# z = Mx by seven products of 2 x 2 blocks instead of eight, with block sums on GpSimd, in a graph attention layer

## What was changed

In groups 1 to 15 (group 0 keeps the four chunks), M and xT are taken as 2 x 2 blocks of 256 x 256, and the four blocks of z come from seven block products, each of 12 matmuls with 256 columns (2 row tiles x 2 chunks x 3 pairs of high and low parts). Four of the products take a sum of blocks of xT, which GpSimd adds from the turned x (t_raw) and which are split like the rest (ScalarE the high part, GpSimd the low one: t_split); the sums of M's blocks are made once by VectorE. Products 1, 6, 7 and 4 add up in one bank, and ScalarE copies the bank out to SBUF after each of the first three; VectorE adds those copies to the banks of products 2, 5 and 3. The low parts of two blocks of z come from GpSimd and two from VectorE. VectorE turns the next x behind the softmax, before its last v part. The results of the residual addition now go back to x_sb, and y is gone. The first three groups have their own order on the engines; the list below leaves out most of theirs, which holds the same operations.

```diff
-        m_split = sb("m_split", [P, C, 2, D], F32R)
+        m_split = sb("m_split", [P, 8, H, 2, W], F32R)
         xT = sb("xT", [P, 2, C, 2, ROWS], F32R)
         zT = sb("zT", [P, C, 2, ROWS], F32R)
+        t_raw = sb("t_raw", [P, 4, H, W])
+        t_split = sb("t_split", [P, 4, H, 2, W], F32R)
+        parts = sb("parts", [P, 6, D])
...
+        Z_ORDER = (1, 2, 6, 5, 7, 4, 3)
+        T_ORDER = (1, 0, 2, 3)
+        A11, A21, A12, A22 = range(4)
+        LEFT = {1: A11, 2: A12, 4: A22, 5: 4, 6: 5, 7: 6, 3: 7}
+        RIGHT_SUM = {5: 0, 6: 1, 7: 2, 4: 3}
+        Z_BANK = {1: 0, 6: 0, 7: 0, 4: 0, 2: 1, 5: 2, 3: 2}
+        V_BANK = (1, 0, 2, 3)
+        FIRST_V_BANK = (0, 1, 2, 3)
...
             step(0, 0, 0, first=True)
-            with engine.Fori(0, (G - 2) // 2) as i:
-                step(2 * i + 1, i, 1)
-                step(2 * i + 2, i + 1, 0)
+            step(1, 0, 1, second=True)
+            step(2, 1, 0, third=True)
+            step(3, 1, 1)
+            with engine.Fori(0, (G - 6) // 2) as i:
+                step(2 * i + 4, i + 2, 0)
+                step(2 * i + 5, i + 2, 1)
+            step(G - 2, (G - 2) // 2, 0)
             step(G - 1, (G - 1) // 2, 1, last=True)
...
+            load_tiles(sp, range(C), 0, 0, x_tile0_loaded)
             for h in range(2):
                 sp.dma_start(wq_raw[:, h * H:(h + 1) * H], wq_rows[:, h * H:(h + 1) * H]).then_inc(wq_loaded[h], 16)
             for j in range(1, C):
                 load_quads(wk_quads[:, C * j:C * j + C], wk_cols[j], wk_loaded[j])
-            load_tiles(sp, range(C), 0, 0, x_tile0_loaded)
+            load_turned(0)
...
+            def right(k, slot, kk, t):
+                if k in RIGHT_SUM:
+                    return t_split[:, RIGHT_SUM[k], kk, t, :]
+                c = kk if k == 1 else H + kk
+                n = 1 if k == 3 else 0
+                return xT[:, slot, c, t, n * W:(n + 1) * W]
+            def z_product(g, slot, k):
+                if k in RIGHT_SUM:
+                    pe.wait_ge(t_low, 4 * (g - 1) + T_ORDER.index(RIGHT_SUM[k]) + 1)
+                for j in range(H):
+                    mm = split_product(product[Z_BANK[k]][:, j * W:(j + 1) * W],
+                                       lambda c, s: m_split[:, LEFT[k], c, s, j * P:(j + 1) * P],
+                                       lambda c, s: right(k, slot, c, s), chunks=range(H), starts=k in (1, 2, 5) and j == 0,
+                                       last=H - 1, goes_on=True)
+                mm.then_inc(z_done, 1)
+            def v_tile(slot, r, banks=V_BANK):
+                split_product(product[banks[r]][:], lambda c, s: xT[:, slot, c, s, r * P:(r + 1) * P],
                               lambda c, s: w_split[:, c, s, :]).then_inc(v_ready, 1)
-            def logits_of(g, slot):
-                pe.wait_ge(z_low, C * g + C)
+            def logits_of(g, slot, first=False):
                 for r in range(R):
+                    if first and r == 0:
+                        pe.wait_ge(first_z_low, C)
+                        pe.wait_ge(m_kept, H)
+                    elif not first and r % H == 0:
+                        pe.wait_ge(z_low, 2 * (g - 1) + r // H + 1)
+                        pe.wait_ge(z_low_pool, 2 * (g - 1) + r // H + 1)
...
-                for i in range(C):
...
-                    if not first and i in (1, 2):
-                        attend(g - 1, 2 * i - 2)
-                        attend(g - 1, 2 * i - 1)
+                pe.wait_ge(turned_low, halves_before(g) + 2)
+                pe.wait_ge(v_low, R if second else R * g - R + 2)
+                z_product(g, slot, 1)
+                z_product(g, slot, 2)
+                if second:
+                    pe.wait_ge(m_sums_low, H)
+                pe.wait_ge(z_kept, 3 * (g - 1) + 1)
+                z_product(g, slot, 6)
+                pe.wait_ge(v_low, R * g - R + 3)
+                z_product(g, slot, 5)
+                pe.wait_ge(z_kept, 3 * (g - 1) + 2)
+                z_product(g, slot, 7)
+                for r in (0, 1):
+                    attend(g - 1, r)
+                pe.wait_ge(z_kept, 3 * (g - 1) + 3)
+                z_product(g, slot, 4)
+                for r in (2, 3):
+                    attend(g - 1, r)
+                pe.wait_ge(z_added, 3 * (g - 1) + 2)
+                z_product(g, slot, 3)
                 if last:
                     end_of(g, slot)
...
-                for r in range(1 if first else R):
-                    pe.wait_ge(z_low, C * g + r + 1)
-                    v_tile(slot, r)
-                    if r == 0:
-                        logits_of(g, slot)
-                if first:
-                    pe.wait_ge(v_low, R)
+                pe.wait_ge(z_added, 3 * (g - 1) + 1)
+                v_tile(slot, 0)
+                logits_of(g, slot)
+                v_tile(slot, 1)
+                v_tile(slot, 2)
+                v_tile(slot, 3)
...
+            def keep(g, i, k):
+                act.wait_ge(z_done, z_place(k, g))
+                nc.scalar.copy(parts[:, i], product[0][:]).then_inc(z_kept, 1)
+            def added_part(g, i, J, n):
+                act.wait_ge(z_added, 3 * (g - 1) + i + 1)
+                nc.scalar.copy(z_block(HIGH, J, n), two_rows(parts[:, 3 + i])).then_inc(z_high, 1)
+            def z21_part(g):
+                act.wait_ge(z_done, z_place(4, g))
+                nc.scalar.copy(z_block(HIGH, 1, 0), two_rows(product[0][:])).then_inc(z_high, 1)
+            def first_z_part(i):
+                act.wait_ge(first_z_ready, i + 1)
+                nc.scalar.copy(zT[:, i, HIGH, :], product[i][:]).then_inc(first_z_high, 1)
+            def t_part(g, i):
+                act.wait_ge(t_added, 4 * (g - 1) + i + 1)
+                nc.scalar.copy(t_split[:, i, :, HIGH, :], t_raw[:, i]).then_inc(t_high, 1)
...
+            def step(g, half, slot, first=False, second=False, third=False, last=False):
+                def turn_part(h):
+                    turn_high(halves_before(g + 1) + h, h, h, xT[:, 1 - slot])
+                def t_parts(tiles):
+                    for i in tiles:
+                        t_part(g + 1, i)
+                if first:
+                    m_sums_part(0)
+                    first_z_part(0)
+                    m_sums_part(1)
+                    first_z_part(1)
+                    first_z_part(2)
+                    turn_part(0)
+                    turn_part(1)
+                    first_z_part(3)
+                    v_part(g, FIRST_TILES[3], 3)
+                    t_parts(T_ORDER[0:2])
+                    keep(g + 1, 0, 1)
+                    t_parts(T_ORDER[2:3])
+                else:
                     act.wait_ge(logits_ready, g)
                     act.wait_ge(v_ready, R * g)
-                for i in range(C):
-                    z_part(g, i)
-                    if not last and i in (1, 2):
-                        turn_high(halves_before(g + 1) + i - 1, i - 1, i - 1, xT[:, 1 - slot])
-                if not first:
-                    normalise(g - 1, 1 - slot)
...
+                    else:
+                        keep(g, 0, 1)
+                        if not last:
+                            turn_part(0)
+                            turn_part(1)
+                        keep(g, 1, 6)
+                        added_part(g, 0, 0, 0)
+                        keep(g, 2, 7)
+                        added_part(g, 1, 1, 1)
+                        z21_part(g)
+                        if not last:
+                            t_parts(T_ORDER[0:2])
+                        added_part(g, 2, 0, 1)
+                        if not last:
+                            t_parts(T_ORDER[2:4])
                     act.wait_ge(out_ready, R * g)
                     v_part(g, 0)
+                        normalise(g - 1, 1 - slot)
                     if not last:
                         v_part(g, 1)
...
                 act.wait_ge(shifted, g + 1)
                 nc.scalar.activation(logits[:], logits[:], ACT.Exp).then_inc(exp_ready, 1)
...
+                if first:
+                    t_parts(T_ORDER[3:4])
+                if second:
+                    v_part(g, 2)
                 if last:
                     v_part(g, 1)
                     v_part(g, 2)
                     v_end_part(0)
                     v_end_part(1)
-                elif not first:
+                elif not first and not second:
+                    v_part(g, 2)
                     v_part(g, 3)
...
+            def add_m(k):
+                near, far, sums = parts[:, k], m_banks[H + k], m_sums[k]
+                dve.wait_ge(m_kept, k + 1)
+                dve.wait_ge(m_ready, H + k + 1)
+                dve.wait_ge(wk_low, C)
+                nc.vector.tensor_tensor(sums[:, 0], near[:, W:D], far[:, W:D], ALU.add).then_inc(m_added, 1)
+                nc.vector.tensor_tensor(sums[:, 2], near[:, 0:W], near[:, W:D], ALU.subtract).then_inc(m_added, 1)
```

(248 more changed lines are left out.)

196 lines of the change are left out of this document (116 added, 80 removed).

## What the kernel has to compute

```python
output = jnp.einsum('bni,io->bno', feature, weight)
q = jnp.einsum('bni,io->bno', feature, wq)
k = jnp.einsum('bni,io->bno', feature, wk)
alpha = jnp.einsum('bno,bmo->bnm', q, k)
alpha = jnp.maximum(alpha, 0.0) * (graph != 0).astype(alpha.dtype)
alpha = jax.nn.softmax(alpha, axis=1)
gnn = jnp.einsum('bnm,bmo->bno', alpha, output)
x = _layernorm(x + gnn, axis=-1)      # feature is x, graph is adj
```

## Baseline

| | before |
|---|---|
| time, median of 3 runs | 485.03 us (484.88 to 487.13) |
| time of the profiled execution | 484.91 us |
| its span | 482.9 us |
| TensorE matmuls (PE), busy | 472.2 us (98%), 2335 instructions |
| TensorE weight loads (PEld), busy | 399.3 us (83%), beside the matmuls |
| VectorE (DVE), busy | 300.9 us (62%), 572 instructions |
| ScalarE (ACT), busy | 182.1 us (38%), 291 instructions |
| GpSimd (POOL), busy | 104.6 us (22%), 116 instructions |
| chain of waits that ended last | PE 94%, DVE 2%, DMA, ACT and issue 1% each |

### Its profile

How to read it: one execution, slowest core, us unless ns; L and a number is a source line. 1 busy time by engine, 2 the same in 40 slices (tenths; PEclk the granted TensorE clock), 3 DMA queues, 4 the chain that set the end, 5 groups by cost and what they waited for, 6 DMA issues and landing times.

```text
span 482.9 us, 6645 instructions
## 1 busy us (share of the span) xinstructions
PE 472.2 (98%) x2335; PEld 399.3 (83%) x2335; DVE 300.9 (62%) x572; ACT 182.1 (38%) x291; POOL 104.6 (22%) x116
## 2 busy tenths in 40 slices
PE   7999999999999999999999999999999999999994
PEld 5888788888888888888888888888888888888884
DVE  4665856657565665756567575656757565675656
ACT  4433343333433334343433434343343434334142
POOL 1103230503113050311305031130503113050013
PEclk9999999999999999999999999999999999999998
DMA  9997119081451808145190814609082450905022
GB/s 208 229 182 189 64 50 213 0 221 41 124 137 50 211 0 192 69 125 135 38 222 0 204 57 116 145 37 223 0 185 76 118 143 25 235 0 174 0 89 87
DMA packets 70873, 55.70 MB, mean 115 GB/s; under 512 B 18640, under 2 KB 53456, under 8 KB 70864
## 3 DMA queue, kind: packets, MB, share of 16 engines
q1 hardware_dynamic: 70416, 55.19, 45.6%
q10 hardware_dynamic: 448, 0.39, 0.3%
HBM read 38.80 MB, written 16.78 MB: 115 GB/s over the span
## 4 chain that ended last, share of the span: by engine, by line
PE 94%; DVE 2%; DMA 1%; ACT 1%; SPq 1%; issue 1%; POOL 0%; POOLq 0%; DVEq 0%; ACTq 0%
PE product L250 70%; PE raw_logits L269 9%; PE attended L303 9%; PE raw_logits L271 3%; PE raw_logits L250 1%; PE attended L250 1%; DMA x_quads<-in_x 1%; SPq L159 0%; DVE zT L529 0%; PE attended L288 0%; SPq L163 0%; DVE blocks L647 0%; DVE logits L616 0%; DVE halfT L517 0%; DVE zT L551 0%
## 5 line engine op out<-in xcount | busy, mean ns | idle before, releaser
L250 PE MATMUL product<-w_split,xT 128*128 128x512 f32 (+1 forms) x780 | 182.1, 388 | 1.7 <-DVE xT L524 1.4
L250 PE MATMUL product<-xT,m_split 128*128 128x512 f32 x768 | 181.7, 389 | 0.0
L250 PEld LDWEIGHTS product<-w_split,xT 128*128 128x128 f32 x780 | 143.7, 188 | 31.7 <-DVE xT L524 1.8
L250 PEld LDWEIGHTS product<-xT,m_split 128*128 128x128 f32 x768 | 144.1, 188 | 29.9
L775 POOL TENSOR_TENSOR xT<-halfT,xT 128x1024 fp32r<-128x1024 f32 x30 | 72.1, 2405 | 301.4 <-ACT xT L400 301.4
L551 DVE TENSOR_TENSOR v<-product,v 128x512 fp32r<-128x512 f32 x63 | 43.4, 689 | 89.6 <-ACT v L428 89.1
L424 ACT CAST zT<-product 128x512 fp32r<-128x512 f32 x64 | 37.6, 589 | 134.2 <-PE product L250 134.1
L551 DVE TENSOR_TENSOR zT<-product,zT 128x512 fp32r<-128x512 f32 x64 | 43.6, 681 | 59.0 <-ACT zT L424 58.9
L435 ACT ACTIVATE y<-y,shift,rstd 128x512 f32<-128x512 f32 x63 | 46.5, 805 | 47.1 <-POOL shift L793 47.1
L428 ACT CAST v<-product 128x512 fp32r<-128x512 f32 x63 | 36.7, 584 | 67.3 <-PE product L250 67.3
L269 PE MATMUL raw_logits<-xT,zT 128*128 128x256 f32 x256 | 60.1, 332 | 0.1
(11 more groups left out here) (64 smaller groups left out, 183.0 us busy)
## 6 DMA issues: line engine op xcount, KB each, us to landing
x_sb<-in_x SPq DMA_DIRECT2D x16, 1024.0 KB, 8.7
x_quads<-in_x SPq DMA_DIRECT2D x60, 256.0 KB, 6.3
out<-y SPq DMA_DIRECT2D x15, 1024.0 KB, 5.4
adj_sb<-in_adj SPq DMA_DIRECT2D x8, 256.0 KB, 4.4
y<-in_L_gnn_wk SPq DMA_DIRECT2D x16, 64.0 KB, 4.2
y<-in_L_gnn_wq SPq DMA_DIRECT2D x2, 512.0 KB, 5.1
out<-y SPq DMA_DIRECT2D x4, 256.0 KB, 2.0
x_sb<-in_L_gnn_weight SPq DMA_DIRECT2D x6, 128.0 KB, 4.4
```

Source lines behind the costliest of these rows:

```text
L250: mm = nc.tensor.matmul(bank, stationary(c, s), moving(c, t), start=(c == 0 and s == t), stop=(c == C - 1 and s == LOW))
```

## A guess before measuring

The prediction took TensorE to bound the steady part: 485.0 - 12.0 (z, 15 groups) + 1.5 (front and first groups) + 1.5 (0.1 us a group) = 476.0 us, between 471.5 and 482.5.

## On the chip

New time over old: 0.984, so faster.

| | before | after |
|---|---|---|
| time, median of the runs | 484.95 us (484.69 to 487.13, 4 runs) | 477.83 us (477.36 to 478.27, 4 runs) |
| ratio to before | | 0.984, 95% interval 0.981 to 0.987 |
| span of the profiled execution | 482.9 us | 475.6 us |

The account below looks back on a forecast made before the run.

Parts of the forecast that it names:

- TensorE bounds the steady part: Steady part: TensorE is busy for all of a 120.00 us stretch; ScalarE, VectorE and GpSimd stay under its time.
- The gain of 0.80 us a group: z on TensorE: 84 matmuls of 256 columns replace 48 of 512, so z goes from 10.88 to 10.08 us a group.
- The allowance of 3 us for gaps: Added to the time: 1.5 us for front and first groups' order, and 1.5 us from 0.1 us a group.
- its 12.0: z's gain of 0.80 us a group over 15 groups: 12.0 us, all on the path of TensorE.
- its rival: Every group: GpSimd slows VectorE or banks come late, TensorE waits over 1 us; about 490 us, chance of slower 0.07.
- The late banks: Second half of the rival: hand-over through ScalarE comes late, TensorE waits over 1 us in every group; slower 0.07.
- The tight spot that was named: VectorE's addition for block 5 ahead of the last product, behind two residual additions and one statistic: about 0.4 us left.

## Afterwards

### Why the prediction was right, and where its terms were off

**What bounds the kernel.** The prediction said that TensorE bounds the steady part, and that its matmuls of z decide. That was right: a steady group takes 27.50 us with TensorE busy for 120.00 of 120.00 us, and it stayed at 27.50 us when all of the new sums on GpSimd and ScalarE were taken out.

**The main cause of the measured 7.1 us.** Seven block products need 84 matmuls of 256 columns where 48 of 512 stood, an eighth fewer columns, but a matmul of 256 columns costs 0.120 us, more than half of 0.227. z went from 10.88 to 10.08 us in each of 15 groups, and the group from 28.24 to 27.50 us. This is shown by a run of its own: with z's full work in 96 matmuls of 256 columns, nothing else changed, a group took 28.94 us and the kernel 495.02 us against 484.72. So halving the width costs 0.70 us a group, leaving out the eighth product (12 x 0.120) gives 1.44, and 0.74 is left.

**The gain of 0.80 us a group.** This was the prediction's term for z, and it is right for z itself: 0.80 measured. The neighbours took 0.06 us of it (the attention products 1.38 instead of 1.36 us each, the first v tile and the logits 6.39 instead of 6.37).

**The allowance of 3 us for gaps.** This is the term that was off, in size and more in place. The prediction took 3 us off its 12.0: 1.5 us for the front and the first groups, and 0.1 us for each of 15 groups. Measured: the front up to group 0's v lost nothing, a steady group lost the 0.06 us of the neighbours and has no gap, and three places lost 4.1 us: 0.83 in group 1, 2.13 in group 3 and 1.13 at the end. So 11.1 us at the steady rate became 7.0, with the 0.3 us by which the two fronts happened to differ 7.3 us of span, and 477.8 us stand against the forecast 476.0. The first groups alone lost 2.96 us, twice their allowance, and that the end would lose was in no term; the steady groups lost 0.9 us where 1.5 were allowed, which hid part of it.

**The end.** ScalarE normalised four tiles (2.94 us from 457.02 us) ahead of the exponential of the last softmax, and TensorE waited 1.19 us for the attention blocks. With two of the four tiles put behind the exponential that wait went, and the end took 45.65 instead of 46.90 us.

**GpSimd and VectorE.** The prediction named as its rival that a busy GpSimd slows VectorE's operations, or that the banks come late through ScalarE. GpSimd does slow them: the mask product went from 0.43 to 1.13 us in the mean, while operations with one input in SBUF and one in PSUM kept their time. But it did not turn the result, since in steady groups TensorE never waited for another engine. It cost where the softmax stood on TensorE's path, in group 1: in a run that left the sums out, its three slowed operations took 1.26 us instead of 3.82, and the gap of 1.34 us was gone (the kernel before had one of 0.46 us there). The late banks were seen in group 3 only, in two gaps of 0.33 and 0.47 us.

**Group 3.** Without the sums all of its loss of 2.13 us was gone (27.50 us), and two steps of it were tried by themselves. One is on ScalarE: its normalisation waits for GpSimd's scale, which stood behind two low parts of the sums, and the exponential stood behind the normalisation. With the normalisation put behind the exponential, and the sums kept, the group took 28.80 us instead of 29.63. The other is the comparison for the mask, which stands ahead of z's first addition and took 2.07 us beside GpSimd's low part of the turned x instead of 0.27. With it moved behind that addition as well, group 3 took 27.94 us, but group 2 went from 27.49 to 27.91, so that the two groups together gained 0.44 us. The last 0.44 us of group 3 were not taken apart.

**The tight spot that was named.** The prediction gave VectorE's addition for block 5, ahead of the last product, 0.4 us of slack. It was somewhat more: in a steady group the addition ended at 200.13 us and the product began at 200.87, 0.74 us later. It caused no gap there. When the mask was moved behind the first addition, this addition came 1.0 us later in group 2, and TensorE lost 0.3 us ahead of that product.

### What to carry to other kernels

Price a scheme that trades columns for more and narrower matmuls by the distance from start to start of matmuls of that width in the kernel's own trace: here an eighth fewer columns of z, 1.36 us by the wide rate, were 0.80 us by the narrow one. Work that goes to engines with room is free only where the bounding engine has a lead on them; look for the places where it has none (the first groups, whose order differs, and the end), and put what feeds it ahead of housekeeping such as a normalisation or a mask. A long queue of GpSimd's operations stretches VectorE's operations with two inputs in SBUF in steady groups too (the mask product took 1.30 us there instead of 0.43), and costs time only in such places.

### What the runs showed of the hardware

Two matmuls of 256 columns take 2 x 0.120 us where one of 512 takes 0.227, so halving the width costs 0.013 us for each wide matmul. A straight line through the two widths would give 0.107 us for 256 columns and 0.013 us for each matmul, whatever its width, but the traces don't bear it out below 256. The logits alternate between 256 and 128 columns; before:

```profile
235.23 0.34 PE L269 MATMUL raw_logits<-xT,zT 128*128 128x256 f32 x1
235.40 0.22 PE L271 MATMUL raw_logits<-xT,zT 128*128 128x128 f32 x1
235.47 0.34 PE L269 MATMUL raw_logits<-xT,zT 128*128 128x256 f32 x1
```

Such a pair takes 0.23 us (16 of them 3.65 us, from 235.06 to 238.71), where the line gives 0.19, and the weight loads there start 0.115 us apart in the mean (235.06, 235.18, 235.29, 235.41 us). Each matmul here has a weight load of its own, so no run tells whether the 0.120 us at 256 columns is a fixed cost beside the columns or lies near a limit of the weight loads.

In the stretches looked at here, an operation of VectorE with two inputs in SBUF that began while one of GpSimd ran, whose inputs lie in SBUF too, was stretched to about the end of that one. In the kernel after, VectorE's probabilities began at 53.72 us and took 1.54 us instead of 0.42; GpSimd's timeline around them:

```profile
53.69 1.28 POOL L1091 TENSOR_TENSOR t_raw<-halfT,t_raw 128x512 f32<-128x512 f32 x1
```

GpSimd's operation had begun 0.03 us earlier and ended at 54.97, VectorE's at 55.26. The comparison that makes the mask, a tensor_scalar with one input, did the same when it came second: 2.07 us in group 3, begun at 111.14, 0.46 us behind a low part of the turned x. In a steady group it began at 192.83, 0.02 us ahead of that low part, and took 0.28. Meanwhile transposes, statistics, reductions and additions with an input in PSUM kept their old times. The Trainium skill's page "SBUF — State Buffer", section "Who interferes with whom", says that an operation of VectorE with two SBUF inputs contends with one of GpSimd that reads SBUF, that a tensor_scalar can too, and that whichever issues later blocks until the other is done. The traces agree: such operations were stretched to about the end of GpSimd's (VectorE's record ended 0.29 us behind it above), and reductions, transposes and additions from PSUM were not. It also goes the other way: a low part of the turned x that began at 65.98 us, while VectorE's subtraction with two inputs in SBUF ran to 66.56, took 2.84 us instead of 2.40.
